# Layer 1's turns: GpSimd adds the kept rows between its additions of rotated rows, no longer behind the q/k multiplications

## The diff under test

In the turns whose feed-forward part is that of layer 1, the two parts of the kept rows are added behind the additions of rotated rows 3 and 6; the wait for the rows' load stands before each part as it did. In turn 16, which has no attention, both parts are added where they were.

```diff
-        def add_x1(n, p):
+        def add_x1(n, p, k):
             pool.wait_ge(xc_ready, 2 * n)
-            for k in range(KD):
-                pool.wait_ge(x1_in, 16 * (2 * p + k + 1))
-                nc.gpsimd.tensor_tensor(x_mid(k, p), x_mid(k, p), x1_chunk[:, :, :], ALU.add).then_inc(x1_added, 1)
+            pool.wait_ge(x1_in, 16 * (2 * p + k + 1))
+            nc.gpsimd.tensor_tensor(x_mid(k, p), x_mid(k, p), x1_chunk[:, :, :], ALU.add).then_inc(x1_added, 1)
...
             if att is None:
                 add_squares(n - 1)
-                add_x1(n, ffn[1])
+                for k in range(KD):
+                    add_x1(n, ffn[1], k)
                 return
             l, p = att
             for m in range(2 * NQ):
...
                 nc.gpsimd.tensor_tensor(t, t, rs[m % 2][:, :], ALU.add).then_inc(added, 1)
+                if m in (3, 6) and ffn is not None and ffn[0] == DEPTH - 1:
+                    add_x1(n, ffn[1], m // 6)
             pool.wait_ge(rn_ready, n + 1)
...
-            if ffn is not None and ffn[0] == DEPTH - 1:
-                add_x1(n, ffn[1])
             follows = n + 1 < DEPTH * NP_
```

## The computation

```python
def _layer(x, wqkv, qs, ksc, wo, lg, lb, w1, b1, w2, b2):
    h = shift_token(x)
    q, k, v = jnp.split(h @ wqkv, 3, axis=-1)            # to 8 heads of 64
    q, k = rotary_xpos(l2norm(q) * qs, l2norm(k) * ksc)
    o = local_attention(q, k, v)                         # windows of 128
    x = x + o @ wo
    h = layernorm(shift_token(x)) * lg + lb
    a, g = jnp.split(h @ w1 + b1, 2, axis=-1)
    return x + (a * gelu(g)) @ w2 + b2

x = x + ffn_0(cond_0(x, ...), ...)       # the kept rows, x1
return x + transformer(cond_1(x, ...))   # _layer twice
```

## The kernel as it stood

| | |
|---|---|
| time, median of 3 (lowest, highest) | 2391.27 us (2388.53, 2393.88) |
| the profiled execution's own time | 2391.53 us |
| its span | 2389.7 us |
| PE busy | 2119.5 us, 89% |
| DVE busy | 1795.1 us, 75% |
| ACT busy | 1083.6 us, 45% |
| POOL busy | 672.2 us, 28% |
| mean granted PE clock | 0.974 |
| chain that ended last, share of the span | PE 36%, DVE 9%, ACT 3%, POOL 1% |

### Its profile

The page is one execution under the profiler, slowest core; times in us unless marked ns, Lnnn a source line. Parts: engine busy times, 40 slices in busy tenths (PEclk is TensorE's granted clock), DMA queues, the critical chain, the costliest instruction groups (busy, mean ns, idle before and its releaser), DMA issues.

```text
span 2389.7 us, 56108 instructions
## 1 busy us (share of the span) xinstructions
PE 2119.5 (89%) x22090; PEld 1386.2 (58%) x22090; DVE 1795.1 (75%) x5458; ACT 1083.6 (45%) x3152; POOL 672.2 (28%) x540
## 2 busy tenths in 40 slices
PE   6888888884999999679669999999999999999996
PEld 5777777773788888433245454555454554545552
DVE  5555555556777776579679888889888898888894
ACT  2333333331223332145446556666555565555662
POOL 0000000003232230354164432334432344423340
PEclk9999999999999999789879999999999999999998
DMA  3000000011324231333200000000000000000000
GB/s 149 12 12 10 12 12 10 12 47 36 78 84 122 81 90 38 94 116 95 71 14 1 14 10 13 13 1 13 1 5 1 19 14 19 10 14 19 15 19 18
DMA packets 64036, 84.34 MB, mean 35 GB/s; under 512 B 14565, under 2 KB 52025, under 8 KB 63785
## 3 DMA queue, kind: packets, MB, share of 16 engines
q1 hardware_dynamic: 57256, 63.65, 8.6%
q0 software_dynamic: 6528, 17.25, 2.5%
HBM read 59.38 MB, written 21.50 MB: 34 GB/s over the span
## 4 chain that ended last, share of the span: by engine, by line
PE 36%; DVE 9%; ACT 3%; issue 2%; POOL 1%; DMA 0%; SPq 0%; DVEq 0%; POOLq 0%
PE bank L1486 10%; PE bank L1459 9%; PE bank L1560 4%; PE bank L1502 4%; PE bank L1536 2%; DVE pr L1797 2%; PE bank L1549 2%; DVE pr L1810 2%; DVE pr L1809 2%; PE bank L1515 1%; PE bank L1529 1%; PE bank L1527 1%; ACT qkT L1708 1%; DVE pT L1815 1%; POOL xn_raw L1389 1%
## 5 line engine op out<-in xcount | busy, mean ns | idle before, releaser
L677 ACT ACTIVATE gelu<-p_h,b 128x360 f32<-128x360 f32 x192 | 107.8, 562 | 273.4 <-PE p_h L618 262.6
L1404 POOL TENSOR_TENSOR qk_rows<-qk_rows,rs 128x512 f32<-128x512 f32 x128 | 162.1, 1272 | 142.7 <-DVE rs L1768 140.7
L1797 DVE CUSTOM_DVE_ANT_0 pr<-bank,mask 128x128 f32<-128x128 f32 (+1 forms) x512 | 158.2, 349 | 46.3 <-PE bank L1529 45.2
L241 ACT ACTIVATE t_f<-p_f 128x32 f32<-128x32 f32 x256 | 50.6, 198 | 268.1 <-PE p_f L169 268.1
L1409 POOL TENSOR_TENSOR qk_rows<-qk_rows,rn 128x512 f32<-128x512 f32 x128 | 164.5, 1318 | 24.0 <-ACT rn L1702 24.0
L750 POOL DMA_INDIRECT rin<-h_rows,tok x72 | 108.8, 1511 | 205.7 <-PE p_t L604 168.2
L506 POOL TENSOR_TENSOR in_sub<-in_sub,slot_consts 128x1152 f16<-128x1152 f16 (+1 forms) x2 | 8.1, 4064 | 560.5 <-DVE in_sub L498 560.5
L1385 POOL TENSOR_TENSOR xn_raw<-x 128x512 f32<-128x512 f32 x16 | 20.3, 1268 | 499.9 <-DVE x L1834 499.9
L304 DVE SCALAR_TENSOR_TENSOR keep<-t_f,cell 128x32 f32<-128x32 f32 x256 | 49.4, 193 | 147.3 <-ACT t_f L241 147.3
L1459 PE MATMUL bank<-wqkv_hi,hs_hi 128*128 128x512 f16 x384 | 146.4, 381 | 13.2 <-DVE wqkv_lo L1282 13.2
L634 PE MATMUL p_y<-w_hi,hid_hi 128*120 128x256 f16 x576 | 157.0, 273 | 0.0
(11 more groups left out here) (311 smaller groups left out, 6958.6 us busy)
## 6 DMA issues: line engine op xcount, KB each, us to landing
w_raw<-in_L_ffn_W SPq DMA_DIRECT2D x16, 1024.0 KB, 9.4
expert_rows<-yout SPq DMA_DIRECT2D x24, 360.0 KB, 3.1
xt<-in_xT_tb SPq DMA_DIRECT2D x4, 1024.0 KB, 9.8
h_rows<-rows SPq DMA_DIRECT2D x32, 128.0 KB, 1.7
xr<-in_x_rows SPq DMA_DIRECT2D x8, 512.0 KB, 5.6
x_kept<-x SPq DMA_DIRECT2D x16, 256.0 KB, 3.1
x_chunk<-x_kept SPq DMA_DIRECT2D x16, 256.0 KB, 2.7
out_features<-x SPq DMA_DIRECT2D x16, 256.0 KB, 2.2
```

Of the source, the lines that this page charges most:

```text
L677: nc.scalar.activation(gelu[u % 3][:, :], p_h[u % 3][:, :], ACT.Gelu, bias=b1[c // CPE][:, j:j + 1], scale=1.0 / E_SCALE).then_inc(gelu_re ...
L1404: nc.gpsimd.tensor_tensor(t, t, rs[m % 2][:, :], ALU.add).then_inc(added, 1)
L1797: last = V.tensor_tensor_reduce(out=pr[g][b % 3][:, i:j], in0=bank[S_BANKS[g]][:, i:j], in1=mask[:, i:j], scale=-1.0, scalar=3e38, op0=ALU ...
```

## Measured

The kernel needs nearly the same time, 0.19% more.

| | before | after |
|---|---|---|
| time, median of 20 runs each (lowest, highest) | 2390.25 us (2388.53, 2393.93) | 2395.23 us (2394.03, 2398.40) |
| span of the profiled execution | 2389.7 us | 2393.0 us |
| PE busy | 2119.5 us | 2117.3 us |
| DVE busy | 1795.1 us | 1804.0 us |
| ACT busy | 1083.6 us | 1083.6 us |

The ratio is 1.0019 (95% interval 1.0012 to 1.0025): the changed kernel is 0.2% slower, where 0.3% faster was forecast. The busy time of PE, ACT and POOL is within 4 us of what it was; DVE is busy 9 us longer with the same 5458 instructions, and DVE's share of the chain nearly doubled. So the question is which DVE instructions became longer, and what became of the expected gain.

The account below looks back on a forecast made before the run. The prediction took DVE, slowed by GpSimd's halves of the next rows, to pace the first attention beats. From 2391.3 us, minus 11 gained and plus 3 lost, it forecast about 2383 us, range 2377 to 2389.

Parts of the forecast that it names:

- Bound and gain: First attention beats: DVE sets the pace, slowed by GpSimd's halves; moving them out gains 6 x 1.8 = 11 us.
- Out of the critical beat: GpSimd's halves of the next rows move up by 3.88 us of waiting and two additions' length, leaving the first beats.
- No wait for the load: Kept parts among the rotations: the second part's load has several us until addition 6, so no wait is expected.
- Cost of the first part: First kept part beside DVE's normalisation: some 0.4 us carried to the first beat, 3 us over seven turns.
- The second part delays addition 7 [...]: nothing: Addition 7 comes under a microsecond later, ahead of the norms that the multiplications wait for; cost nothing.
- The sum: Whole kernel: 2391.3 us less 11 gained plus 3 lost over seven turns, about 2383 us.
- The strongest opposite way: First part stalls DVE 1.3 us, beats start later: +9 us, -7 us, 2393 us; slower by over 0.2%: chance 0.05.

## Review

### Why the prediction was wrong

In each of the seven turns DVE does, in this order: rotations 0 to 7 of the q and k rows, with the normalisation of the feed-forward rows between rotations 3 and 4; one short operation on the norms of q and k; gates 0 to 5 of the feed-forward part, each a product, a cast and a subtraction; and then the attention beats, which begin with a mask. GpSimd adds each rotation's rows (addition 0 to 7), multiplies them by the norms, and writes the f16 halves of the next pair's rows.

The main cause, outright: the kept rows' additions, placed among GpSimd's additions of rotated rows, collide with DVE instructions. By them or by what they push, DVE is held up at the normalisation, at the norms and at gate 0, in each of seven turns, and gate 1 starts 3.0 us late. The first attention beat then comes 2.30 us later (1.74 us in the last turn), 15.5 us in all. The gain that the move was forecast to bring came, 12.0 us between the two profiled executions, and was spent on that.

- **Bound and gain: right in kind.** The prediction said that DVE sets the pace of the first beats, that it was slowed there by GpSimd's halves of the next rows, and that these would move out. They did: the slowest scalings of the first beat, 1.11 and 1.26 us, take 0.28 and 0.35 us, PE is busy 15.43 of 16 us instead of 14.25, and from the first mask to the turn's end a turn takes 34.1 us instead of 35.6 to 35.8 (36.7 and 37.3 in two turns whose clock dipped). The forecast was 1.8 us in six turns, 11 us; the turns at full clock gave 1.5 to 1.6 us, and the 12.0 us of the profiles come near the 11 only because some 2.6 us of them are the two dips, which is luck. With nothing but the halves moved ahead of the kept parts the kernel took 2382.57 us, 8.1 us less than before.
- **"Out of the critical beat": true, but not into an empty place.** The prediction put the halves' new place at nothing. They now run beside DVE's last two gates. In the changed kernel gate 4's subtraction takes 1.54 us in the turns with halves and 0.69 us in the last turn, which has none (1.42 us before, beside a kept part), and the first mask comes 2.30 us late in the former and 1.74 us in the latter: 0.57 us in six turns, 3.4 of the 15.5 us. With the halves moved alone this cost nothing, as DVE had stood idle 0.79 us ahead of the first mask; but it used that idle time up, so that it no longer cushioned the other delays.
- **No wait for the load: right.** The two parts started straight behind additions 3 and 6 in every turn.
- **Cost of the first part, "some 0.4 us": too small.** The term came from a subtraction stretched in a stream of multiplications. Here the first part starts right behind addition 3, without a gap, so DVE's second normalising operation is held as the first one already was: the pair takes 2.98 us instead of 2.06, +0.92 us. When the part was held until the normalisation was done, it ran beside rotation 4 and cost nothing, and the changed kernel fell from 2395.23 to 2388.20 us.
- **"The second part delays addition 7 [...]: nothing": this step failed.** It looked at who waits for addition 7, and nobody does. It did not look at what runs beside it at its new time. Addition 7 now starts together with DVE's norms instead of half a microsecond ahead of them (0.77 to 1.29 us, +0.5), and gate 0 waits behind these. With an addition behind rows 6 and none beside the normalisation, gate 1 and the first mask still came 1.3 us late, and the kernel took 2389.86 us.
- **The step left out: gate 0 had a gap to itself.** Before, addition 7 ended 1.55 us ahead of the first multiplication, and DVE ran most of gate 0 in that silence (1.85 us from gate 0 to gate 1). The multiplications start when ACT has the norms ready, only 0.6 us later than before, while gate 0 is 1.4 us later; so gate 0's cast and subtraction take 1.28 and 1.41 us instead of 0.43 and 0.69: +1.6 us. With the multiplications held until gate 0 was done, the changed kernel took 2390.96 us; with that and the held first part, 2385.63 us.
- **The sum.** 0.92 + 0.5 + 1.6 = 3.0 us at gate 1, and 3.2 us at gate 5. The first mask is 2.3 us late, since DVE had stood idle 0.79 us ahead of it. Over seven turns that is 15.5 us where 3 us were allowed. The strongest opposite way, with the first part holding DVE for 1.3 us and 9 us lost, had the right sign for part of the right reason; its chance of 0.05 was too low.

The trace agrees with the Trainium skill, "SBUF — State Buffer", section "Who interferes with whom": a DVE instruction with two SBUF inputs contends with a GpSimd instruction that reads SBUF, and copies, casts and `tensor_scalar` contend in their two-port modes, while one with a single SBUF input outside these modes doesn't, nor does `tensor_reduce`. Every stretched row here is of the first two kinds (0.74 to about 1.6 us, 0.43 to 1.28, 0.77 to 1.29, 0.69 to 1.41 us). The rotations, which read a PSUM bank and an SBUF table, kept 0.68 and 0.41 us, and their `tensor_reduce` 0.67 us, beside GpSimd's additions.

What stays open: no run leaves the second part among the rotations and the norms alone, so the norms' 0.5 us was not taken away separately; it is read from the kernel with both holds, where gates 0 and 1 are 0.5 us late. Nor does a run keep the kept parts among the rotations with the halves elsewhere; the halves' share is read from the last turn, which has none.

### What to carry to other kernels

When an operation moves on an engine whose work holds up another's, list what the other engine runs beside it at the old and at the new time, and also beside everything that it pushes or lets move up; that nobody waits for a result does not make its place free. Price a meeting by the nearest row in which the same form starts behind a running operation, not by an average in a stream, and look for small silences that a chain lives in (here 1.55 us of GpSimd, and 0.79 us of DVE ahead of the beats). A turn that lacks one of the operations is a control that costs no run. The cheapest order here was the simplest, 2382.57 us: the operation that was in the way goes first, and the one that nobody waits for goes last.

### What the runs showed of the hardware

- Of the DVE forms that stretched here, an instruction that starts while a GpSimd instruction runs ends only after that one does (some 1500 cases in the eight traces, and none otherwise), so its time is set by when it starts. The norms' operation over 64 elements per partition, started at 2074.94 us beside an addition that ends at 2076.16 us, took 1.29 us. In the kernel before it took 0.77 us, and that was no free run either: it started 0.55 us after an addition did and ended some 0.05 us after it, in all sixteen turns. A scaling of 128 elements took 1.11 us beside the halves and 0.27 us alone. It works the other way too: the kept part takes 1.64 us beside the normalisation and 1.18 us beside a rotation.
- Two turns of the kernel before had a granted clock of 0.89 in their first 16 us of attention and took 1.0 and 1.6 us longer from the first mask on. PE had been busy 14.71 and 14.25 us of those 16; in the four like turns without a dip, with the clock at 1.00, it was busy 14.17 to 14.29 us, so its busy time does not tell the turns apart, and why these two dipped stays open. None of turns 9 to 14 of the changed kernel has a dip, so some 2.6 us of the 12.0 us regained are the clock's.
- In the profiled execution with both holds the granted clock of the stretch from 100 to 1000 us, in front of the transformer, was 0.71, against 0.98 in the kernel before. PE was busy 780.32 and 779.48 us in it, and this execution was no slower (2385.32 us beside a median of 2385.63).
